# Reordered front and last stage of a decoder layer, and six scan states one batch at a time

### Which function is being tuned?

```python
x = x + mamba(layernorm(x), ...)              # x: (16, 128, 256), two batches of 128 tokens for each core
x = x + wkv(16, 128, 256, w, u, layernorm(x), ctx_2048)
x = x + ffn(layernorm(x), weight, bias)       # ternary weight: w_t = clip(round(weight / scale), -1, 1) * scale

def mamba(h):                                 # 512 channels, 16 states, convolution over 4 tokens
    hidden, gate = split(h @ in_proj_w)
    u = silu(causal_conv(hidden) + conv_b)
    dt_in, B, C = split(u @ x_proj_w)         # 128, 16 and 16 columns
    dt = softplus(dt_in @ dt_proj_w + dt_proj_b)
    for each token:                           # the scan
        state = state * exp(dt * A) + (dt * u) * B
        y = sum over states of state * C
    return ((y + u * D) * silu(gate)) @ out_proj_w

def wkv(k, v):                                # per channel, over the tokens: p and q are decayed running sums
    y = (A * p + E * vt) / (A * q + E);  p = A2 * p + E2 * vt;  q = A2 * q + E2
```

### What was edited?

Six states (10 to 15) in place of four are scanned one batch at a time, in pairs. The inputs of batch 1 for states 10 to 13 come from diagonals. In the front, half of `w_hid` is loaded by ScalarE's queue, the first SiLU and the order of the products with `w_x` are moved, the WKV biases are made partly on VectorE and kept transposed, and the work to keep TensorE awake is longer. In the tail, batch 0's output product, both residuals, the gate products and the sums stand elsewhere. In the last stage ScalarE normalises batch 1, and the order of the final products and moments changes. `z` takes the place of `conv` in memory, and some PSUM banks are others. What isn't shown are the declarations, bank numbers and GpSimd's part of the biases.

```diff
-WARM_UP = 8
-AWAKE_XN = (0, 1)
+WARM_UP = 10
+AWAKE_XN = (0, 3)
 AWAKE_KEYS, AWAKE_SUMS = (5, 2), (3, 5)
-RING, DECAYS, STATES, INPUTS, DIAGS = 2, 5, 6, 5, 4
+RING, DECAYS, STATES, INPUTS, DIAGS = 2, 4, 6, 4, 4
 SPLIT = 3
-BY_BATCH = 4
-SUM_LAG = 3
+GATE_AFTER = [10, 14]
+BY_BATCH = 6
+SUM_LAG = 5
...
-    by_diagonal = [(n, b) for n in range(1, NSTATE - BY_BATCH) for b in range(NB) if n < SPLIT or b == 1]
-    by_act = [(n, 0) for n in range(SPLIT, NSTATE - BY_BATCH)]
-    by_act += [(n, b) for b in range(NB) for n in range(NSTATE - BY_BATCH, NSTATE)]
+    by_diagonal = [(n, b) for n in range(1, NSTATE - 2) for b in range(NB) if n < SPLIT or b == 1]
+    by_act = [(n, 0) for n in range(SPLIT, NSTATE)] + [(n, 1) for n in pairs[-1]]
...
-    TAPS = [(0, 1), (0, 2), (0, 3), (2, 1), (2, 2), (3, 1), (2, 3), (3, 2), (3, 3)]
+    TAPS = [(m, j) for m in (0, 2, 3) for j in range(1, KCONV)]
...
-            for i in range(2):
-                sp.dma_start(w_hid[:, 2 * i:2 * i + 2], hid_w[:, 2 * i:2 * i + 2]).then_inc(ld[f"w_hid{i}"], 16)
+            sp.dma_start(w_hid[:, 2:4], hid_w[:, 2:4]).then_inc(ld["w_hid1"], 16)
             sp.dma_start(w_x[:, :, :], x_proj_w).then_inc(ld["w_x"], 16)
...
+            pe.wait_ge(bonus_ok, CT + 4)
+            pe.wait_ge(upd_ok, CT + 2)
+            for i, bias in enumerate((upd_bias, out_bias)):
+                for c in range(CT):
+                    last = nc.tensor.transpose(psum[:, 7, (i * CT + c) * P:(i * CT + c + 1) * P], bias[:, c, :], ident[:, :])
+            last.then_inc(bias_tr, 1)
             pe.wait_ge(ld["w_x"], 16)
-            for i in range(MT):
+            for i in range(2):
                 dt_low(i)
-                if i == MT - 1:
-
-                    pe.wait_ge(tern_sum, 1)
-                    nc.tensor.matmul(psum[:, 0, 0:1], ones[:, :], tern[:, 0:1], start=True, stop=True).then_inc(tern_total, 1)
                 bc_rows(i)
+            dt_low(2)
+            dt_low(3)
+            bc_rows(2)
             pe.wait_ge(ld["w_dt"], 16)
             pe.wait_ge(dtin_ok, 1)
             dt_product(0)
+            pe.wait_ge(tern_sum, 1)
+            nc.tensor.matmul(psum[:, 2, 0:1], ones[:, :], tern[:, 0:1], start=True, stop=True).then_inc(tern_total, 1)
             dt_product(1)
             dt_product(2)
-
-            pe.wait_ge(bc_ok, 1)
+            pe.wait_ge(biasT_ok, 1)
             dt_product(3)
-            pe.wait_ge(one_row_ok, 2)
-            spread(0, 2).then_inc(b_spread, 1)
-            for b in range(NB):
-                last = nc.tensor.transpose(psum[:, 1, b * NSTATE:(b + 1) * NSTATE], bcT[0:NSTATE, b * T:(b + 1) * T],
-                                           ident[0:NSTATE, 0:NSTATE])
-            last.then_inc(b_tr, 1)
-            spread(1, 3).then_inc(c_spread, 1)
-
-            def start_y(b):
-
-                pe.wait_ge(skip_ok, MT)
-                pe.wait_ge(b_ok, 1) if b else pe.wait_ge(tern_scale, 2)
-                for m in range(MT):
-                    nc.tensor.matmul(psum[:, b, m * P:(m + 1) * P], skipped[:, m, b * T:(b + 1) * T], ident[:, :],
-                                     start=(m == 0), stop=True, is_transpose=True, skip_group_check=True)
-
-            for h in range(2):
+            bc_rows(3)
+
+            def transposed_product(h):
+
                 pe.wait_ge(dt_ok, 2 * h + 2)
                 pe.wait_ge(dtu_ok, 2 * h + 2)
                 for b in range(NB):
@@ -412,21 +412,39 @@
                         last = nc.tensor.transpose(psum[:, 4 + 2 * h, (2 * b + i) * P:(2 * b + i + 1) * P],
                                                    dtu[:, 2 * h + i, b * T:(b + 1) * T], ident[:, :])
                 last.then_inc(dtu_tr, 1)
...
-            for b in range(NB):
-                start_y(b)
+
+            transposed_product(0)
+            pe.wait_ge(one_row_ok, 2)
+            pe.wait_ge(bc_ok, 1)
+            spread(0, 0).then_inc(b_spread, 1)
+            for b in range(NB):
+                last = nc.tensor.transpose(psum[:, 3, b * NSTATE:(b + 1) * NSTATE], bcT[0:NSTATE, b * T:(b + 1) * T],
+                                           ident[0:NSTATE, 0:NSTATE])
+            last.then_inc(b_tr, 1)
+            spread(1, 1).then_inc(c_spread, 1)
+            pe.wait_ge(ld["w_gate"], 16)
+            pe.wait_ge(tern_scale, 2)
+            gate_product(0)
+            transposed_product(1)
+
+            def start_y(b):
+
+                pe.wait_ge(skip_ok, MT)
+                pe.wait_ge(c0_ok, 1) if b else pe.wait_ge(in_early, MT)
+                for m in range(MT):
+                    nc.tensor.matmul(psum[:, b, m * P:(m + 1) * P], skipped[:, m, b * T:(b + 1) * T], ident[:, :],
+                                     start=(m == 0), stop=True, is_transpose=True, skip_group_check=True)
             summed = 0
             for k in range(RING_FROM, TAIL_FROM):
                 fill(k)
                 if k == RING_FROM + 1:
-                    pe.wait_ge(ld["w_gate"], 16)
-                    pe.wait_ge(in_early, MT)
-                    gate_product(0)
-                if k == RING_FROM + 3:
-                    pe.wait_ge(c0_ok, 1)
-                    gate_product(1)
-                lag = SUM_LAG + (k < RING_FROM + 6) + (k < RING_FROM + 10)
-                while k > RING_FROM + 4 and summed <= k - lag:
+                    for b in reversed(range(NB)):
+                        start_y(b)
+                if k in GATE_AFTER:
+                    pe.wait_ge(b_ok, 1)
+                    gate_chunk(1, GATE_AFTER.index(k))
+                while k > RING_FROM + 4 and summed <= k - SUM_LAG:
                     add_up(summed)
                     summed += 1
...
-                pe.wait_ge(bonus_ok, 2 * CT + 6)
-                for i, bias in enumerate((upd_bias, out_bias)):
-                    nc.tensor.matmul(psum[:, 6 + b, i * CT * T:(i + 1) * CT * T], ident[:, :],
-                                     bias[:, :, :].rearrange("p c t -> p (c t)"), start=(i == 0), stop=True, skip_group_check=True)
+                pe.wait_ge(scan_ok, UNITS - 2)
+                for i in range(2 * CT):
+                    nc.tensor.matmul(psum[:, 6 + b, i * T:(i + 1) * T], biasT[:, i // CT, i % CT * P:(i % CT + 1) * P], ident[:, :],
+                                     start=(i == 0), stop=True, is_transpose=True, skip_group_check=True)
             pe.wait_ge(ld["w_out"], 16)
-            p0, l0, p1, l1a, l1b = range(TAIL_FROM, UNITS)
+            p0, r0, l0, p1, r1, l1a, l1b = range(TAIL_FROM, UNITS)
             fill(p0)
-            for k in range(summed, TAIL_FROM - 2):
+            for k in range(summed, TAIL_FROM - 3):
                 add_up(k)
+            fill(r0)
+            add_up(TAIL_FROM - 3)
+            add_up(TAIL_FROM - 2)
             fill(l0)
-            add_up(TAIL_FROM - 2)
+            add_up(TAIL_FROM - 1)
             fill(p1)
-            add_up(TAIL_FROM - 1)
+            add_up_tail(p0)
+            fill(r1)
+            add_up_tail(r0)
+            add_up_tail(l0)
             fill(l1a)
             fill(l1b)
-            add_up_tail(p0)
-            residual(0)
-            add_up_tail(l0)
             sum_weights()
             z_transpose(0)
             z_transpose(1)
+            residual(0)
             add_up_tail(p1)
+            pe.wait_ge(w_cen_ok, 1)
+            residual(1)
             out_product(0, 0)
             out_product(1, 0)
+            out_product(2, 0)
+            out_product(3, 0)
+            add_up_tail(r1)
             add_up_tail(l1a)
             add_up_tail(l1b)
-            out_product(2, 0)
-            out_product(3, 0)
             z_transpose(2)
             z_transpose(3)
-            pe.wait_ge(w_cen_ok, 1)
-            residual(1)
             for m in range(MT):
                 out_product(m, 1)
...
@@ -528,7 +550,6 @@
                 for c in range(CT):
                     last = nc.tensor.transpose(psum[:, 6 + b, c * P:(c + 1) * P], x3[:, b, c * P:(c + 1) * P], ident[:, :])
                 last.then_inc(x3_tr, 1)
-            for b in range(NB):
                 pe.wait_ge(x3T_ok, b + 1)
...
+            nc.scalar.dma_start(w_hid[:, 0:2], hid_w[:, 0:2]).then_inc(ld["w_hid0"], 16)
...
+            silu(0)
             first_tap(3)
             tap_product(POOL_BLOCK, 3, tap_products[:, 2, :], products_ok)
-            for m in CONV_ORDER:
+            for m in CONV_ORDER[1:]:
                 silu(m)
...
@@ -653,7 +676,7 @@
             for p in range(len(pairs)):
                 for m in range(MT):
                     tail_decays(p, m)
-                for _ in range(2 if p + 1 < len(pairs) else BY_BATCH):
+                for _ in range(2):
...
-            for b in range(NB):
+            def normalise_by_act(b):
+
+                act.wait_ge(ln_mv[1], b + 1)
+                nc.scalar.activation(shift[:, 0:1], meanvar[1][:, b, 0:1], ACT.Copy, scale=-1.0).then_inc(shift_ok, 1)
                 inverse_deviation(1, b)
```

(152 more changed lines are left out.)

### What did one profiled run look like?

How to read it: one execution, slowest core, us unless ns; L and a number is a source line. 1 busy time by engine, 2 the same in 40 slices (tenths; PEclk the granted TensorE clock), 3 DMA queues, 4 the chain that set the end, 5 groups by cost and what they waited for, 6 DMA issues and landing times.

```text
span 86.4 us, 1447 instructions; the slowest of 8 cores (85.4 to 86.4 us)
## 1 busy us (share of the span) xinstructions
PE 75.5 (87%) x500; PEld 63.3 (73%) x500; DVE 66.6 (77%) x110; ACT 62.2 (72%) x139; POOL 56.8 (66%) x51
## 2 busy tenths in 40 slices
PE   5967975999949899999899999977999999999370
PEld 5936752367747477999799999966988888998240
DVE  5460639159999993999999999999969652899940
ACT  4375477909999999999999999999993040363430
POOL 5338998950899998089999999999998000001400
PEclk9997599999999999999999999999999999999999
DMA  1969800000699995100000000000000000000003
GB/s 28 209 153 295 300 39 0 0 0 8 84 184 276 264 287 212 41 0 0 8 0 0 4 0 0 0 0 8 0 0 0 0 0 0 0 8 0 0 4 118
DMA packets 2631, 5.47 MB, mean 63 GB/s; under 512 B 432, under 2 KB 1344, under 8 KB 2496
## 3 DMA queue, kind: packets, MB, share of 16 engines
q1 hardware_dynamic: 2480, 5.24, 23.1%
q10 hardware_dynamic: 144, 0.13, 0.4%
HBM read 5.10 MB, written 0.28 MB: 62 GB/s over the span
## 4 chain that ended last, share of the span: by engine, by line
ACT 46%; PE 31%; DVE 8%; DMA 6%; issue 4%; SPq 1%; DVEq 0%
ACT decay L609 22%; ACT scan_in L552 11%; ACT tail_decay L609 7%; PE psum L349 6%; DMA w_hid<-hid_w 6%; PE psum L314 5%; PE psum L435 4%; PE psum L357 3%; PE psum L363 3%; PE psum L304 2%; ACT dt L605 2%; PE psum L534 2%; DVE p L881 1%; DVE ratio L898 1%; DVE q L881 1%
## 5 line engine op out<-in xcount | busy, mean ns | idle before, releaser
L1012 POOL TENSOR_TENSOR state<-state,c_rep 128x1024 f32<-128x1024 f32 (+1 forms) x17 | 34.6, 2051 | 3.1 <-DVE state L818 2.7
L818 DVE TENSOR_TENSOR_SCAN state<-decay,psum 128x1024 f32<-128x1024 f32 (+1 forms) x13 | 25.2, 1948 | 1.6 <-ACT decay L609 1.6
L609 ACT ACTIVATE decay<-dt,A_neg 128x254 f32<-128x254 f32 x48 | 20.3, 500 | 0.0
L301 PE MATMUL psum<-diag_b,dtuT 128*128 128x128 f32 x104 | 17.2, 282 | 1.6 <-ACT diag_b L558 1.2
L301 PEld LDWEIGHTS psum<-diag_b,dtuT 128*128 128x128 f32 x104 | 14.7, 191 | 3.3 <-DVE state L818 1.4
L304 PE MATMUL psum<-ident,scan_in 128*128 128x128 f32 x68 | 14.5, 278 | 1.3 <-ACT scan_in L552 1.0
L314 PE MATMUL psum<-ident,state 128*128 128x128 f32 x120 | 15.5, 273 | 0.0
L314 PEld LDWEIGHTS psum<-ident,state 128*128 128x128 f32 x120 | 13.6, 141 | 0.2
L552 ACT ACTIVATE scan_in<-dtuT,b_col 128x512 f32<-128x512 f32 x17 | 11.6, 713 | 0.0
L1017 POOL TENSOR_TENSOR x3b<-x,ffn_bias 128x256 f32<-128x256 f32 x2 | 1.5, 728 | 14.2 <-DVE x L908 14.2
L304 PEld LDWEIGHTS psum<-ident,scan_in 128*128 128x128 f32 x68 | 8.7, 142 | 2.5 <-DVE state L818 1.5
(11 more groups left out here) (133 smaller groups left out, 123.4 us busy)
## 6 DMA issues: line engine op xcount, KB each, us to landing
c_rep<-c_rows SPq DMA_DIRECT2D x1, 1152.0 KB, 12.3
w_hid<-hid_w SPq DMA_DIRECT2D x2, 256.0 KB, 5.7
w_gate<-gate_w SPq DMA_DIRECT2D x1, 512.0 KB, 8.6
c_rep<-c_rows SPq DMA_DIRECT2D x1, 512.0 KB, 9.0
w_out<-out_proj_w SPq DMA_DIRECT2D x1, 512.0 KB, 13.1
w_x<-x_proj_w SPq DMA_DIRECT2D x1, 320.0 KB, 6.9
w_dt<-dt_proj_w SPq DMA_DIRECT2D x1, 256.0 KB, 7.6
w_ffn<-ffn_wT SPq DMA_DIRECT2D x1, 256.0 KB, 7.8
```

The costliest lines, as they stand in the source:

```text
L301: last = nc.tensor.matmul(to, dtuT[:, b, cols], diag_b[:, (made - 1) % DIAGS, :], start=True, stop=True)
L609: nc.scalar.activation(to, dt[:, m, :].rearrange("p (b t) -> p b t", b=NB)[:, :, 1:T], ACT.Exp, scale=A_neg[:, m, n:n + 1]).then_inc(decay ...
L818: nc.vector.tensor_tensor_scan(unit_states(k), by.rearrange("p c t -> p (c t)"), source, 0.0, ALU.mult, ALU.add).then_inc(scan_ok, 1)
L1012: nc.gpsimd.tensor_tensor(s, s, cs, ALU.mult).then_inc(prod_ok, 1)
```

### How long did it take before?

| | before |
|---|---|
| time, median of 3 runs | 88.44 us (88.19 to 90.2) |
| profiled execution | 88.23 us; span 86.4 us on the slowest core |
| busy: TensorE, VectorE, ScalarE, GpSimd | 75.5, 66.6, 62.2, 56.8 us |
| scans (L818) | 18 of them, 34.2 us |
| products with C on GpSimd (L1012) | 17, 34.6 us |
| decays on ScalarE (L609) | 64, 26.9 us |
| scan inputs on ScalarE (L552) | 17, 11.6 us |
| granted clock of TensorE, mean by core | 0.977 to 1.000 |

### What was predicted before the run?

From the seventh state VectorE was taken as the bound, ScalarE and GpSimd close behind, then TensorE behind the last scans; 0.5 + 0.7 - 0.3 + 0.8 + 0.4 + 1.1 = 3.2 us off 88.44 gave 85.2 us, range 83.8 to 86.7.

### Faster or slower?

Slower: a run takes 4.3% more time than it did.

| | before | after |
|---|---|---|
| time, median | 88.44 us when measured first, 89.32 us over the four runs of both jobs | 92.15 us (91.53 to 92.55, 4 runs) |
| profiled execution | 88.23 us, span 86.4 us | 91.53 us, span 89.7 us |
| scans, products with C, decays, scan inputs | 34.2, 34.6, 26.9, 11.6 us | 34.4, 34.7, 26.7, 10.3 us |
| diagonals on VectorE | 11, 2.9 us | 13, 7.6 us |
| VectorE, TensorE busy | 66.6, 75.5 us | 73.3, 77.9 us |

The changed kernel takes 1.0428 times the time of the kernel before (95% interval 1.0317 to 1.0538): slower, where I forecast 85.2 us.

The account below looks back on a forecast made before the run.

Parts of the forecast that it names:

- The middle loses two diagonals less their overlap, 0.3 us.: Middle, from the seventh state: no gain, and VectorE's two more diagonals, less their overlap, cost 0.3 us.
- Two scan inputs less on ScalarE.: Middle: the change takes two of seventeen scan inputs, 0.6 us each, away from ScalarE, with the same scan columns.
- 0.5 for the weights: Front: the first hidden product waits 0.97 us for weights; issuing them earlier on another queue saves about 0.5 us.
- 0.7 for the order: Front: small B/C products moved behind the step product, and the earlier first SiLU, give 0.7 us.
- a term I set to nothing: Front: the clock may stay higher with more warm-up, counted at nothing.
- 0.8 us for residual and output product: Tail, TensorE: batch 1's residual and half of batch 0's output product leave the stretch before the second attention result: 0.8 us.
- 0.4 us for the biases: Tail, TensorE: biases set by transposes instead of two 256-column products save 0.4 us.
- Last stage, forecast 1.1 us: Last stage: batch 0's moments after the last add and its final product earlier: 1.3 us, 1.1 after moments on VectorE.
- The rival named, C's rows landing late: Scans: B and C copied some 2 us later stall VectorE about 4 us, ending at 89.3 us; slower given 0.04.

### Why was the prediction wrong?

**The main cause.** A diagonal is a small SBUF-to-SBUF operation with which VectorE turns B into a scan input. The change makes those of batch 1 for states 10 to 13 two at a time, because a unit of the tail holds two states: twice, two diagonals stand between two scans. The end of a scan has by then released GpSimd's product with C, and the second diagonal ends only with that product: the pair takes 2.6 us where one diagonal takes 0.26, 4.7 us in all. With at most one diagonal between two scans, and all else unchanged, the kernel took 89.72 us in place of 92.15. With the same number of diagonals made in two pairs in the old kernel, that kernel took 92.71 us in place of 88.45. The Trainium skill, page "SBUF — State Buffer", section "Who interferes with whom", states that `tensor_scalar` between SBUF tiles can run in a mode that takes both of VectorE's port pairs, one of which is GpSimd's, and that whichever operation comes first then holds it for its whole length; by that page's rule this is what is to be expected, and the trace agrees: 2.63 us for the pair, ending 0.1 us after the 2.38 us product. The runs show the exclusion; that it is the port comes from the page.

**"The middle loses two diagonals less their overlap, 0.3 us."** This is the step that failed. The count of diagonals was right and the price was read from a row in which each stood alone behind a scan. The grouping follows from the loop in the diff (all diagonals up to the next unit's highest state), and I didn't look at it. It measured 2.4 us of time in place of 0.3. About 1.4 us of that is seen on the cores that kept a mean granted clock of 0.99 or more (median end 88.8 us with the pairs, 87.4 with single diagonals); the rest goes with the lower clock: 9 of 32 cores had a mean of 0.977 to 0.981 with the pairs, and none had with single diagonals.

**"Two scan inputs less on ScalarE."** The sum of ScalarE's work was right (11.6 to 10.3 us), but six states scanned one batch at a time put three pairs of states of batch 0 in a row. VectorE scans one in 2.3 us; ScalarE needs 4.4 us for its decays, made for both batches at once, and its two inputs. I had no term for that. With the diagonals taken apart VectorE waited 3.4 us for decays. Leaving out the decays of the last four states as well (the output is then not the layer's) took 87.46 us in place of 89.72. Going back to four states took 88.05 us: the six states, with the new tail, cost 1.7 us even without the stalls.

**Front, forecast 1.2 us (0.5 for the weights, 0.7 for the order).** The direction was right. On the core shown the first decay starts 3.3 us earlier (3.0 by the medians of the cores). The hidden products start 0.3 us earlier (0.15 by the medians), where I forecast 0.5, and run in 3.69 us in place of 5.38 at a granted clock of 1.00 in place of 0.68, a term I set to nothing. About 1 us of the gain can be put down to that: on the one core of the old kernel on which they took 3.69 us the first decay started 1 us earlier than on the core with 5.38. Whether the longer work to keep TensorE awake or the missing 0.97 us wait for weights kept the clock up wasn't run apart. I also misread the order of the B/C products: only one of the two stood between the last low-rank product (17.41) and the step product (18.71), beside the copy that the step product waits for, and one still does. A third of the gain was lost again: the last `dt*u`, two SBUF inputs on VectorE, took 1.42 us in place of 0.41 under a GpSimd operation. With four states put back, the cores that kept their clock ended 1.4 us earlier than in the old kernel, but the time was only 0.9935 of it: nearly always some core dropped to a mean clock near 0.975 and ended near 86 us. In the one execution in which none did it was 87.35 us.

**Tail, forecast 0.8 us for residual and output product, 0.4 us for the biases.** The biases' time on TensorE fell as forecast (0.44 us for four transposes, 0.87 before for two products). The other term had the wrong sign. I took work moved ahead of the last product as removed, but TensorE had no idle time there: the output product of batch 0 (1.73 us) and the sums left by the longer lag stand in front of the last sums, and the last gating waited 2.52 us for TensorE in place of 0.66, also with the decays out of the way. From the end of the last scan to the end of the last output product it was 5.8 us before (66.20 to 71.95) and 6.7 after (68.66 to 75.36).

**Last stage, forecast 1.1 us.** Nothing came of it: 12.26 us before and 12.27 after from the scan layer's last output product to the last output, biases included. The add of batch 1 does come 0.5 us earlier, but batch 0's moments behind it hold ScalarE's in-order queue (1.35 us of waiting), so the copy that feeds the last product is late. With the old stage put back in the kernel with four states, nearly the same stretch was 0.5 us shorter (11.3 us in place of 11.8).

**The rival named, C's rows landing late, didn't happen:** GpSimd's products with C waited for VectorE's scans (7.4 us in all), not for a transfer.

By the medians of the time, the two pairs cost 2.4 us and six states in place of four with the new tail 1.7 us, and the rest of the change gains 0.4 us: 3.7 us in all (88.44 to 92.15). The forecast had 0.3 us lost, 0.8 us gained and 2.7 us gained for the same three, so each of them missed by 2.1 to 2.5 us. On the cores that kept their clock the order is another: the pairs cost 1.4 us, the six states 2.9 us (87.4 to 84.5 without them), and the rest gains 1.4 us (85.9 to 84.5). What stays open is how much of the cost of the six states is the order of the tail on TensorE; that wasn't run alone.

### What carries over to other kernels?

When VectorE and GpSimd hand tiles to each other, count small SBUF-to-SBUF operations of VectorE by where they stand, not by their number: one between two scans is nearly free if it is issued as the scan ends, and the next one may last as long as GpSimd's operation. Before a stage's order is changed, compare what each engine needs per unit in the new order, with the decays of both batches charged to the batch that comes first. Work moved on an engine without idle time is not removed: look at what now stands in front of the last item.

### What did the runs show of the hardware?

- A `tensor_scalar` of 128x128 in float32 took 0.26 us, and 2.44 us when a GpSimd product of 2.38 us had started ahead of it; scans with one input in SBUF and one in PSUM ran beside the same product in 2.27 us.
- A wait of TensorE of 1.5 to 2 us in the tail was followed on some cores by a fall to the lower clock (8 sums in 1.92 us in place of 1.04) and on others of the same execution not; a core so hit ended 1 to 2 us later. As the slowest core counts, a gain that comes with such waits was hardly seen in the time: with four states it was 1.4 us on the cores that kept their clock and 0.4 us in the median time.
